# The one-hot stage of a token router: bf16 operands, eight tokens per batch innermost, the token's number in two parts

## The chip, the cores and the metric

One core of a Trainium2 chip runs the whole program in one launch. The metric is the device time of one execution in microseconds (us), as the median over several executions of the same program. TensorE (PE), VectorE (DVE), ScalarE (ACT), GpSimd (POOL) and SyncE (SP, which issues most transfers) run side by side and are ordered by semaphores alone.

## What is computed

Two transformer layers over 8192 tokens (128 sequences of 64) of 128 channels. The first layer has self-attention, attention to a second input, and a mixture of 8 experts of which each token uses 2. The second has attention and a plain MLP. The change lies between the attention and the experts of the first layer, where the reference says:

```python
router_weights = softmax(xf @ rw + rb, axis=-1)
topw, topi = top_k(router_weights, K)                 # K = 2 of E = 8
topw = softmax(topw, axis=-1)
combine = zeros((T, E)).at[arange(T)[:, None], topi].add(topw)
h = gelu(einsum('td,edf->etf', xf, w1) + b1[:, None, :], approximate=False)
eo = einsum('etf,efd->etd', h, w2) + b2[:, None, :]
out = einsum('etd,te->td', eo, combine)
```

The kernel doesn't run every expert on every token. It gives each of the 16384 pairs (token, chosen expert) a slot, sorted by expert and padded to whole tiles of 128 slots. There are NT = 136 tiles, each of one expert. The expert phase then gathers the tokens of a tile, and for that it needs a table `r.token`: for every slot (row 0 to 127 of tile 0 to 135), the number of the token that sits there.

## The kernel before

Phases follow one another with a barrier of all engines between them: constants, attention of the two blocks (to about 596 us of the span), `route_phase` (596 to 650 us), `expert_phase` (from 650 us), and the second layer.

`route_phase` (line 1995) runs in one block, each engine with its own stream:

- **Head.** POOL makes the token numbers (`toki`, `tok2`, lines 2169 to 2172) and then the softmax terms (lines 2173 to 2184). PE counts tokens per expert and ranks them (lines 2060 to 2063). DVE turns this into slots (lines 2110 to 2132), and splits each slot into its tile (slot >> 7) and its row (slot & 127), in `rowf`, for all 128 pairs (choice, token tile) of each partition.
- **One-hot stage.** It inverts the table: `ps_tok[row, tile]` is a sum over matmuls, one for each of the 128 columns of `rowf`. The stationary operand is the one-hot of the row (128 x 128), the moving operand the one-hot of the tile times the token's number (128 x 136). Columns are taken in batches of HOT = 4, so 32 batches, with HS = 4 buffers for each tile. `over_batches` (line 2035) peels the first and last four batches and loops over the rest. For each batch DVE makes `tile_eq` (line 2139) by comparing `c.num` (0 to 135 in each partition) with the tile, and `row_hot` (line 2144) by comparing it with the row. ACT multiplies `tile_eq` by the token's number into `tile_hot`, one instruction for each column of the batch (line 2094, the scale is a column of `tok2`). PE runs HOT matmuls (line 2070), all in f32. Each f32 matmul shows in the trace as two passes. Four batches before the end DVE also takes a reciprocal (line 2149) that POOL waits for.
- **Tail.** DVE computes the expert of each tile (lines 2153 to 2157), waits for the last matmul, copies `ps_tok` to `r.token` as integers (line 2159), then `r.expert` and the weights (lines 2161 to 2165). `n.clear()` clears the phase's semaphores on POOL and ends in a barrier.

SP meanwhile loads the experts' weights (lines 2048 to 2056), for which the expert phase waits. The work's order on each engine is that of the code: a wait holds all that stands behind it on its engine.

```python
dve.tensor_tensor(tile_eq[:, s], c.num[:, None, :].broadcast_to([P, HOT, NT]),
                  tile_of[:, bass.ts(b, HOT)][:, :, None].broadcast_to([P, HOT, NT]), ALU.is_equal)
```

Of the kernel before, what the change touches and what calls it, by code (L numbers as in the profile page):

```python
# [6 lines left out]
BF16 = mybir.dt.bfloat16  # L7
ALU = mybir.AluOpType
ACT = mybir.ActivationFunctionType
AX = mybir.AxisListType  # L10

P = 128
# [15 lines left out]
TT = T // P  # L28
TU = 8
NT = -(-(2 * T // P + E - 1) // TU) * TU  # L30
HOT = 4
HS = 4
HB = 4
L1, L2, L3 = 20, 44, TT - GP
# [12 lines left out]
def by_expert(a, part, first, end):  # L47

    return a[:, part].rearrange("p (e t) -> p e t", t=end - first)
# [1945 lines left out]
def route_phase(nc, c, r, tag, experts, used):  # L1995
# [4 lines left out]
    with ExitStack() as ctx:  # L2000
        n = Names(nc, ctx, tag)
        ps_rank = n.ps("ps_rank", [P, E * TT])
        ps_tot = n.ps("ps_tot", [P, E])
        ps_tok = n.ps("ps_tok", [P, NT])
        ps_e = n.ps("ps_e", [1, NT])
        w = {m: n.sb("w_" + m, [P, TT, E]) for m in ("sh", "ex", "slot", "eq")}
        half = n.sb("half", [P, TT, E // 2])
# [2 lines left out]
        cei = n.sb("cei", [P, E], I32)  # L2010
        sloti = n.sb("sloti", [P, 2, TT], I32)
        rowi = n.sb("rowi", [P, 2, 2, TT], I32)
        rowf = n.sb("rowf", [P, 2, 2, TT])
        slotf = n.sb("slotf", [P, 2, TT])
        toki = n.sb("toki", [P, 2, TT], I32)
        tok2 = n.sb("tok2", [P, 2 * TT])
        after = n.sb("after", [P, 2, E])
        past = n.sb("past", [P, 2])
        row_hot = n.sb("row_hot", [P, HS, HOT, P])
        tile_eq = n.sb("tile_eq", [P, HS, HOT, NT])  # L2020
        tile_hot = n.sb("tile_hot", [P, HS, HOT, NT])
        made, chain = n.sem("made"), n.sem("chain")
        tot_ready, rank_ready = n.sem("tot_ready"), n.sem("rank_ready")
        sh_ready, ex_ready, sum_ready, inv_ready = (n.sem("sh_ready"), n.sem("ex_ready"), n.sem("sum_ready"),
# [3 lines left out]
        tok_ready = n.sem("tok_ready")  # L2028
        sum_half, p2_ready = n.sem("sum_half"), n.sem("p2_ready")
        past_ready, expert_ready = n.sem("past_ready"), n.sem("expert_ready")  # L2030
        row_ready, tile_ready = n.sem("row_ready"), n.sem("tile_ready")
        hot_ready, hot_used = n.sem("hot_ready"), n.sem("hot_used")
        nb = 2 * TT // HOT

        def over_batches(eng, hot):


            for s in range(HS):
                hot(s, s)
            with eng.Fori(1, nb // HS - 1) as q:  # L2040
                for s in range(HS):
                    hot(q * HS + s, s)
            for s in range(HS):
                hot(nb - HS + s, s)
        with nc.Block() as block:
# [12 lines left out]
            @block.tensor  # L2058
            def _(pe):
                pe.matmul(ps_tot[:, :], c.ones[:, :], by_expert(r.upto, *COUNTED[2])[:, :, TT - L3 - 1], start=True, stop=True).then_inc(  # L2060
                    tot_ready, 1)
                pe.matmul(ps_rank[:, :], c.tri[:, :], r.both[:, :], start=True, stop=False)
                pe.matmul(ps_rank[:, :], c.ones[:, :], r.upto[:, :], start=False, stop=True).then_inc(rank_ready, 1)

                def hot(b, s):

                    pe.wait_ge(row_ready, b + 1)
                    pe.wait_ge(hot_ready, b + 1)
                    for i in range(HOT):
                        mm = pe.matmul(ps_tok[:, :], row_hot[:, s, i, :], tile_hot[:, s, i, :],  # L2070
                                       start=(isinstance(b, int) and b == 0 and i == 0),
                                       stop=(isinstance(b, int) and b == nb - 1 and i == HOT - 1))
                    mm.then_inc(hot_used, 1)
                over_batches(pe, hot)
                pe.wait_ge(past_ready, 1)
                pe.matmul(ps_e[:, 0:P], past[:, 0:1], c.ident[:, :], start=True, stop=True)
                pe.matmul(ps_e[:, P:NT], past[:, 1:2], c.ident[:, 2 * P - NT:P], start=True, stop=True).then_inc(
                    expert_ready, 1)

            @block.scalar  # L2080
            def _(act):
                act.wait_ge(sh_ready, 2)
                act.activation(w["ex"][:, :, :], w["sh"][:, :, :], ACT.Exp)
                act.activation(v["e2"][:, :], v["d2"][:, :], ACT.Exp).then_inc(ex_ready, 1)

                act.wait_ge(tok_ready, 1)

                def hot(b, s):

                    act.wait_ge(tile_ready, b + 1)  # L2090
                    if beyond(b, HS - 1):
                        act.wait_ge(hot_used, b - HS + 1)
                    for i in range(HOT):
                        ins = act.activation(tile_hot[:, s, i, :], tile_eq[:, s, i, :], ACT.Copy,
                                             scale=tok2[:, bass.ds(b * HOT + i, 1)])
                    ins.then_inc(hot_ready, 1)
                over_batches(act, hot)
                act.wait_ge(dp_ready, 1)
                act.activation(v["ed"][:, :], v["dp"][:, :], ACT.Exp).then_inc(ed_ready, 1)

            @block.vector
            def _(dve):
# [17 lines left out]
                for part, first, end in COUNTED:  # L2120
                    ins = dve.tensor_tensor(w["slot"][:, first:end, :],
                                            by_expert(ps_rank, part, first, end).rearrange("p e t -> p t e"),
                                            ce["base"][:, None, :].broadcast_to([P, end - first, E]), ALU.add)
# [9 lines left out]
                tile_of = rowf[:, 0].rearrange("p c t -> p (c t)")  # L2133
                row_of = rowf[:, 1].rearrange("p c t -> p (c t)")

                def hot(b, s):
                    if beyond(b, HS - 1):
                        dve.wait_ge(hot_ready, b - HS + 1)
                    dve.tensor_tensor(tile_eq[:, s], c.num[:, None, :].broadcast_to([P, HOT, NT]),
                                      tile_of[:, bass.ts(b, HOT)][:, :, None].broadcast_to([P, HOT, NT]),  # L2140
                                      ALU.is_equal).then_inc(tile_ready, 1)
                    if beyond(b, HS - 1):
                        dve.wait_ge(hot_used, b - HS + 1)
                    dve.tensor_tensor(row_hot[:, s], c.num[:, None, 0:P].broadcast_to([P, HOT, P]),
                                      row_of[:, bass.ts(b, HOT)][:, :, None].broadcast_to([P, HOT, P]),
                                      ALU.is_equal).then_inc(row_ready, 1)
                    if isinstance(b, int) and b == nb - HS:
                        dve.wait_ge(sum_ready, 1)
                        dve.reciprocal(v["inv"][:, :], v["sum"][:, :]).then_inc(inv_ready, 1)
                over_batches(dve, hot)  # L2150


# [3 lines left out]
                linked(dve.tensor_scalar(past[:, :], past[:, :], float(E - 1), None, ALU.min))  # L2156
                dve.tensor_copy(r.slot[:, :, :], sloti[:, :, :]).then_inc(past_ready, 1)
                dve.wait_ge(hot_used, nb)
                dve.tensor_copy(r.token[:, :], ps_tok[:, :])
                dve.wait_ge(expert_ready, 1)  # L2160
                dve.tensor_copy(r.expert[:, :], ps_e[:, :])
                dve.wait_ge(den_ready, 1)
# [3 lines left out]

            @block.gpsimd
            def _(pool):
                for i in range(2):
                    pool.iota(toki[:, i, :], [[P, TT]], base=0, channel_multiplier=1).then_inc(made, 1)  # L2170
                pool.wait_ge(made, 2)
                pool.tensor_copy(tok2[:, :], toki[:, :, :].rearrange("p c t -> p (c t)")).then_inc(tok_ready, 1)
                pool.tensor_tensor(w["sh"][:, :, :], r.lg[:, :, :], r.top1[:, :, None].broadcast_to([P, TT, E]),
                                   ALU.subtract).then_inc(sh_ready, 1)
                pool.tensor_tensor(v["d2"][:, :], r.top2[:, :], r.top1[:, :], ALU.subtract).then_inc(sh_ready, 1)

                def sums():
                    pool.wait_ge(ex_ready, 1)
                    pool.tensor_tensor(half[:, :, :], w["ex"][:, :, 0:E // 2], w["ex"][:, :, E // 2:E],
                                       ALU.add).then_inc(sum_half, 1)  # L2180
                    pool.wait_ge(sum_half, 1)
                    pool.tensor_tensor(half[:, :, 0:2], half[:, :, 0:2], half[:, :, 2:4], ALU.add).then_inc(sum_half, 1)
                    pool.wait_ge(sum_half, 2)
                    pool.tensor_tensor(v["sum"][:, :], half[:, :, 0], half[:, :, 1], ALU.add).then_inc(sum_ready, 1)
                sums()

                pool.wait_ge(inv_ready, 1)
                pool.tensor_tensor(v["p2"][:, :], v["e2"][:, :], v["inv"][:, :], ALU.mult).then_inc(p2_ready, 1)
                pool.wait_ge(p2_ready, 1)
                pool.tensor_tensor(v["dp"][:, :], v["p2"][:, :], v["inv"][:, :], ALU.subtract).then_inc(dp_ready, 1)  # L2190
                for s in used:
                    pool.sem_clear(s)
                pool.wait_ge(ed_ready, 1)
                pool.tensor_tensor(v["den"][:, :], v["ed"][:, :], c.ones[:, 0:TT], ALU.add).then_inc(den_ready, 1)
# [281 lines left out]
```

## Time and profile before

| | us |
|---|---|
| median of 3 executions | 1415.08 (1414.61 to 1416.2) |
| the profiled execution's own time | 1418.87 |
| its span, first to last instruction | 1416.9 |
| time around the span | 1.97 |
| one-hot stage: first comparison of DVE to the copy of the token table | 604.89 to 647.31, 42.42 |
| mean granted TensorE clock over the span | 0.951 of full speed |

A row of the trace's views names the line of the kernel, the engine, the operation, what it writes and reads (buffer numbers left out), the shape, and a count. "LDWEIGHTS" is the load of the stationary operand, which overlaps matmuls; ends of matmuls are modelled. A granted clock of 1.00 is 2.4 GHz and 0.50 is 1.2 GHz. What stands in brackets is the engine's idle time before the instruction and who ended it.

### The profile page before, as it was taken

To read this page: it belongs to the slowest core of one execution; us is meant where nothing else is said; L and a number is where in the kernel's file an instruction comes from. 1 tells how busy PE (TensorE), PEld (TensorE's weight loads), DVE (VectorE), ACT (ScalarE), POOL (GpSimd) and SP (SyncE) were. 2 spreads that over 40 slices of the span, in tenths; PEclk is the share of its full clock that TensorE was granted. 3 is DMA by queue.
4 is the path that set the end of the run, shared out by engine and by line. 5 is a ranking of instruction groups with operands and counts; after the bars stand their busy time and mean duration, and the time that the engine had idled before them with its cause. 6 is when DMAs were issued, how large, how long until landed. Compare 5 with 4: busy or idle time off the path is not lost. (4 is left out here: it accounts for less than half of the span.)

```text
span 1416.9 us, 60514 instructions
## 1 busy us (share of the span) xinstructions
PE 1249.8 (88%) x23142; PEld 1050.1 (74%) x23142; DVE 955.4 (67%) x2154; ACT 997.3 (70%) x2080; POOL 901.4 (64%) x1432
## 2 busy tenths in 40 slices
PE   4999999989999998787999999922898888898997
PEld 2778877777887888676999999921676676676775
DVE  3888888867788874695555555524899999864331
ACT  1777777767888884185778877713888888875553
POOL 2577777776766773205999998847677777414331
PEclk9999999999999998598999999965899999999999
DMA  4234333333222220131233223322233333111221
GB/s 123 75 107 119 117 112 111 107 91 86 87 81 82 83 66 25 52 90 29 82 84 87 80 80 80 89 68 66 66 89 90 89 89 89 44 59 54 73 67 45
DMA packets 140281, 113.91 MB, mean 80 GB/s; under 512 B 17184, under 2 KB 113952, under 8 KB 140192
## 3 DMA queue, kind: packets, MB, share of 16 engines
q1 hardware_dynamic: 131744, 95.42, 23.0%
q0 software_dynamic: 8448, 17.32, 5.1%
q8 instruction: 54, 0.88, 0.3%
q14 instruction: 35, 0.29, 0.1%
HBM read 78.55 MB, written 34.08 MB: 79 GB/s over the span
## 5 line engine op out<-in xcount | busy, mean ns | idle before, releaser
L859 DVE TENSOR_REDUCE at_mx<-at_ps_s 128x16 f32<-128x1024 f32 x128 | 156.0, 1219 | 90.9 <-PE at_ps_s L581 46.0
L792 ACT ACTIVATE at_pt<-at_ps_t 128x1024 f32<-128x1024 f32 x128 | 130.5, 1020 | 54.6 <-PE at_ps_t L602 53.8
L785 ACT ACTIVATE at_pr<-at_dd 128x1024 f32<-128x1024 f32 x128 | 135.2, 1056 | 34.6 <-DVE at_dd L867 34.6
L2266 POOL DMA_INDIRECT ex_xg<-x,ex_ti x136 | 143.5, 1055 | 24.2 <-issue 22.6
L2372 DVE COPY ex_wt<-experts 128x1156 f32 x136 | 105.0, 772 | 79.5 <-DVE ex_y L2378 76.2
L2334 ACT ACTIVATE ex_hg<-ex_ps_h,ex_wt 128x128 f32<-128x128 f32 x544 | 154.9, 377 | 1.2 <-PE ex_ps_y L2295 1.2
L867 DVE TENSOR_TENSOR at_dd<-at_ps_s,at_mx 128x1024 f32<-128x1024 f32 x128 | 153.6, 1201 | 0.1
L2286 PE MATMUL ex_ps_h<-ex_xt,ex_wt 128*128 128x128 f32 x1088 | 147.9, 279 | 1.3 <-ACT ex_xt L2326 1.0
L1933 POOL DMA_INDIRECT l_yg<-rows,l_sl x128 | 125.6, 981 | 31.8 <-issue 29.6
L602 PE MATMUL at_ps_t<-ident,at_pr 128*128 128x128 f32 x1024 | 139.1, 279 | 5.7 <-issue 3.8
L2295 PE MATMUL ex_ps_y<-ex_wt,ex_hg 128*128 128x128 f32 x1088 | 143.6, 275 | 0.4 <-ACT ex_hg L2334 0.4
L2286 PEld LDWEIGHTS ex_ps_h<-ex_xt,ex_wt 128*128 128x128 f32 x1088 | 133.5, 193 | 6.2 <-issue 3.7
L2295 PEld LDWEIGHTS ex_ps_y<-ex_wt,ex_hg 128*128 128x128 f32 x1088 | 132.3, 192 | 0.6 <-ACT ex_hg L2334 0.6
L602 PEld LDWEIGHTS at_ps_t<-ident,at_pr 128*128 128x128 f32 x1024 | 112.6, 141 | 23.6 <-issue 15.6
L616 PE MATMUL at_ps_o<-at_pt,vx 128*32 128x64 f32 x4096 | 122.8, 222 | 5.3 <-issue 3.8
L621 PE MATMUL at_ps_o<-at_pt,count 128*32 128x64 f32 x4096 | 121.9, 220 | 6.2 <-issue 6.2
L1040 POOL TENSOR_TENSOR at_rcx<-at_rc,own 128x256 f32<-128x256 f32 x64 | 39.3, 613 | 132.7 <-DVE at_rc L875 132.7
L616 PEld LDWEIGHTS at_ps_o<-at_pt,vx 128*32 128x32 f32 x4096 | 95.2, 110 | 32.4 <-ACT at_pt L792 22.0
L621 PEld LDWEIGHTS at_ps_o<-at_pt,count 128*32 128x32 f32 x4096 | 97.5, 111 | 7.0 <-issue 7.0
L1211 PEld LDWEIGHTS l_ps_s<-mlp_w,mlp_hid 128*128 128x128 f32 x512 | 67.1, 191 | 31.8 <-issue 29.6
L1031 POOL TENSOR_TENSOR at_qb<-at_qt,side 128x256 f32<-128x256 f32 x128 | 74.5, 613 | 23.9 <-ACT at_qt L765 18.3
L581 PEld LDWEIGHTS at_ps_s<-at_kb,at_qb 32*128 32x128 f32 x2048 | 65.3, 191 | 32.2 <-issue 32.2
(250 smaller groups left out, 3207.4 us busy)
## 6 DMA issues: line engine op xcount, KB each, us to landing
rows<-ex_y SPq DMA_DIRECT2D x136, 64.0 KB
x<-at_ln_out SPq DMA_DIRECT2D x32, 256.0 KB, 3.2
at_kx<-in_xt SPq DMA_DIRECT2D x16, 256.0 KB, 2.8
at_qx<-in_xt SPq DMA_DIRECT2D x16, 256.0 KB, 2.8
at_vin<-in_xt SPq DMA_DIRECT2D x16, 256.0 KB, 2.9
at_xr<-in_x SPq DMA_DIRECT2D x16, 256.0 KB, 3.0
cx<-in_ctx SPq DMA_DIRECT2D x16, 256.0 KB, 3.2
x1t<-at_xt SPq DMA_DIRECT2D x16, 256.0 KB, 3.3
```

What stands on the lines that cost most here:

```text
L602: tr = pe.transpose(ps_t[:, b, r, :], pr[:, p, r, 2 * b:2 * b + 2, :], c.ident[:, :])
L616: pe.matmul(ps_o[32 * r:32 * r + 32, SEQ * b:SEQ * b + SEQ], c.vx[:, 0, QB * h + b, r, 24 * f:24 * f + 32], pt[:, 2 * h + b // 2, b % 2, r ...
L621: mm = pe.matmul(ps_o[32 * r:32 * r + 32, GT // 2:GT // 2 + SEQ], c.count[:, b, f, :], pt[:, 2 * h + b // 2, b % 2, r, SEQ * f:SEQ * f + SEQ],
L785: act.activation(pr[:, p], dd[:, p], ACT.Exp, scale=SCALE).then_inc(p_ready, 1)
L792: act.activation(pt[:, 2 * h + p], ps_t[:, :, :, :], ACT.Copy).then_inc(pt_ready, 1)
L859: dve.tensor_reduce(mx[:, p], ps_s[:, :, 4 * p:4 * p + 4, :], AX.X, ALU.max).then_inc(mx_ready, 1)
L867: dve.tensor_tensor(dd[:, p], ps_s[:, :, 4 * p:4 * p + 4, :], mx[:, p, :, :, None].broadcast_to([P, 4, 4, SEQ]), ALU.subtract).then_inc(d_ ...
L1933: pool.indirect_dma_start(out=yg[:, a.u, choice, t, :], out_offset=None, in_=rows, in_offset=bass.IndirectOffsetOnAxis(ap=sl[:, a.u, choic ...
L2266: pool.indirect_dma_start(out=xg[:, s, :], out_offset=None, in_=x_src, in_offset=bass.IndirectOffsetOnAxis(ap=ti[:, s:s + 1], axis=0)).the ...
L2286: mm = pe.matmul(ps_h[s % HB][:, f, :], wt[:, s % HB, W1 + P * f:W1 + P * f + P], xt[:, s % HB, :], start=True, stop=True)
L2295: mm = pe.matmul(ps_y[s % 2][:, :], hg[:, s % 2, f, :], wt[:, s % HB, W2 + D * f:W2 + D * f + D], start=(f == 0), stop=(f == FC - 1))
L2334: ins = act.activation(hg[:, s % 2, f, :], ps_h[s % HB][:, f, :], ACT.Gelu, bias=wt[:, s % HB, B1 + f:B1 + f + 1])
```

## The change

All of it is in `route_phase`. The one-hots become bf16, a batch is 8 columns, and the batch's index is the innermost of every one-hot tile, so that the operands of DVE run over 8 neighbouring bf16 values and the operands of PE step by 8 elements (16 bytes). The token's number 128 * t + p (t the token tile, p the partition) is carried by two one-hots in one moving operand of 272 columns: ACT scales `tile_eq` by p (`c.tilef`, once for the whole batch), DVE multiplies it by 128 * (t + 1) (`block_of`). After the last matmul two instructions put the number together: maximum of 0 and (second half - 128), plus the first half; an empty slot stays 0. POOL makes a bf16 copy of 0 to 135, each 8 times (`numbers`), ahead of its other work.

```diff
-HOT = 4
+HOT = 8
...
-        ps_tok = n.ps("ps_tok", [P, NT])
+        ps_tok = n.ps("ps_tok", [P, 2 * NT])
...
-        rowf = n.sb("rowf", [P, 2, 2, TT])
+        rowf = n.sb("rowf", [P, 2, 2, TT], BF16)
...
-        tok2 = n.sb("tok2", [P, 2 * TT])
+        block_of = n.sb("block_of", [P, 2 * TT], BF16)
+        numbers = n.sb("numbers", [P, NT, HOT], BF16)
+        past_tok = n.sb("past_tok", [P, NT])
...
-        row_hot = n.sb("row_hot", [P, HS, HOT, P])
-        tile_eq = n.sb("tile_eq", [P, HS, HOT, NT])
-        tile_hot = n.sb("tile_hot", [P, HS, HOT, NT])
+        row_hot = n.sb("row_hot", [P, HS, P, HOT], BF16)
+        tile_eq = n.sb("tile_eq", [P, HS, NT, HOT], BF16)
+        tile_hot = n.sb("tile_hot", [P, HS, 2 * NT, HOT], BF16)
...
+        block_ready = n.sem("block_ready")
...
                     pe.wait_ge(row_ready, b + 1)
+                    pe.wait_ge(block_ready, b + 1)
                     pe.wait_ge(hot_ready, b + 1)
                     for i in range(HOT):
-                        mm = pe.matmul(ps_tok[:, :], row_hot[:, s, i, :], tile_hot[:, s, i, :],
+                        mm = pe.matmul(ps_tok[:, :], row_hot[:, s, :, i], tile_hot[:, s, :, i],
...
-                act.wait_ge(tok_ready, 1)
...
-                    for i in range(HOT):
-                        ins = act.activation(tile_hot[:, s, i, :], tile_eq[:, s, i, :], ACT.Copy,
-                                             scale=tok2[:, bass.ds(b * HOT + i, 1)])
-                    ins.then_inc(hot_ready, 1)
+                    act.activation(tile_hot[:, s, 0:NT, :], tile_eq[:, s, :, :], ACT.Copy,
+                                   scale=c.tilef[:, 0:1]).then_inc(hot_ready, 1)
...
+                dve.wait_ge(tok_ready, 2)
+
                 def hot(b, s):
...
-                    dve.tensor_tensor(tile_eq[:, s], c.num[:, None, :].broadcast_to([P, HOT, NT]),
-                                      tile_of[:, bass.ts(b, HOT)][:, :, None].broadcast_to([P, HOT, NT]),
+                    dve.tensor_tensor(tile_eq[:, s], numbers[:, :, :],
+                                      tile_of[:, None, bass.ts(b, HOT)].broadcast_to([P, NT, HOT]),
                                       ALU.is_equal).then_inc(tile_ready, 1)
...
-                    dve.tensor_tensor(row_hot[:, s], c.num[:, None, 0:P].broadcast_to([P, HOT, P]),
-                                      row_of[:, bass.ts(b, HOT)][:, :, None].broadcast_to([P, HOT, P]),
+                    dve.tensor_tensor(row_hot[:, s], numbers[:, 0:P, :],
+                                      row_of[:, None, bass.ts(b, HOT)].broadcast_to([P, P, HOT]),
                                       ALU.is_equal).then_inc(row_ready, 1)
+                    dve.wait_ge(tile_ready, b + 1)
+                    dve.tensor_tensor(tile_hot[:, s, NT:2 * NT, :], tile_eq[:, s],
+                                      block_of[:, None, bass.ts(b, HOT)].broadcast_to([P, NT, HOT]),
+                                      ALU.mult).then_inc(block_ready, 1)
...
                 dve.wait_ge(hot_used, nb)
-                dve.tensor_copy(r.token[:, :], ps_tok[:, :])
+                linked(dve.tensor_scalar(past_tok[:, :], ps_tok[:, NT:2 * NT], float(-P), 0.0, ALU.add, ALU.max))
+                dve.tensor_tensor(r.token[:, :], past_tok[:, :], ps_tok[:, 0:NT], ALU.add)
...
-                for i in range(2):
-                    pool.iota(toki[:, i, :], [[P, TT]], base=0, channel_multiplier=1).then_inc(made, 1)
-                pool.wait_ge(made, 2)
-                pool.tensor_copy(tok2[:, :], toki[:, :, :].rearrange("p c t -> p (c t)")).then_inc(tok_ready, 1)
+                pool.tensor_copy(numbers[:, :, :], c.num[:, :, None].broadcast_to([P, NT, HOT])).then_inc(tok_ready, 1)
+                pool.iota(toki[:, :, :], [[0, 2], [P, TT]], base=P, channel_multiplier=0).then_inc(made, 1)
+                pool.wait_ge(made, 1)
+                pool.tensor_copy(block_of[:, :], toki[:, :, :].rearrange("p c t -> p (c t)")).then_inc(tok_ready, 1)
```

## Rows read from the trace of the kernel before

**Rows 1.** Stretches: us, busy PE, PEld, DVE, ACT, POOL; PE clock, DMA share, GB/s.

```profile
604.00:608.00 4.00, 0.84 (x4) 0.87 (x5) 3.90 (x9) 2.29 (x8) 0.00 (x0) 0.50 1.18 278
608.00:612.00 4.00, 4.00 (x28) 4.00 (x28) 4.00 (x8) 3.89 (x13) 0.00 (x0) 0.75 1.19 292
612.00:640.00 28.00, 26.43 (x186) 22.64 (x185) 28.00 (x46) 28.00 (x92) 0.00 (x0) 1.00 0.05 11
```

**Rows 2.** Groups of instructions, 604.5 to 648.9 us: count, busy us, mean ns, idle before.

```profile
L2094 ACT ACTIVATE rt_tile_hot<-rt_tile_eq,rt_tok 128x136 f32<-128x136 f32 x128 | 39.7, 395 | 7.4 <-DVE rt_tile_eq L2139 7.3
L2070 PE MATMUL rt_ps_tok<-rt_tile_hot,rt_row_hot 128*128 128x136 f32 x256 | 37.7, 294 | 9.5 <-ACT rt_tile_hot L2094 7.8
L2139 DVE TENSOR_TENSOR rt_tile_eq<-num,rt_rowf 128x544 f32<-128x544 f32 x32 | 22.9, 717 | 0.0
```

**Rows 3.** Instructions in order of time, steady part: start us, us, instruction.

```profile
611.68 30.00 ACT L2094 ACTIVATE rt_tile_hot<-rt_tile_eq,rt_tok 128x136 f32<-128x136 f32 x97
...
614.79 0.71 DVE L2139 TENSOR_TENSOR rt_tile_eq<-num,rt_rowf 128x544 f32<-128x544 f32 x1
615.43 0.68 DVE L2144 TENSOR_TENSOR rt_row_hot<-num,rt_rowf 128x512 f32<-128x512 f32 x1
...
616.03 0.71 DVE L2139 TENSOR_TENSOR rt_tile_eq<-num,rt_rowf 128x544 f32<-128x544 f32 x1
```

**Rows 4.** Instructions in order of time, the stage's start.

```profile
604.89 0.73 DVE L2139 TENSOR_TENSOR rt_tile_eq<-num,rt_rowf 128x544 f32<-128x544 f32 x1
...
607.16 5.08 PE L2070 MATMUL rt_ps_tok<-rt_tile_hot,rt_row_hot 128*128 128x136 f32 x30 [7.12 <-ACT rt_tile_hot L2094]
```

**Rows 5.** Instructions in order of time, the stage's end.

```profile
645.15 0.16 DVE L2153 TENSOR_TENSOR rt_after<-tilef,rt_ce_end 128x16 f32<-128x16 f32 x1
645.35 0.17 DVE L2155 TENSOR_REDUCE rt_past<-rt_after 128x2 f32<-128x16 f32 x1
...
647.31 0.30 DVE L2159 CAST token<-rt_ps_tok 128x136 uint32<-128x136 f32 x1 [1.33 <-PE rt_ps_tok L2070]
```

**Rows 6.** Groups by shape on DVE, 579 to 592 us: contiguous and strided reads.

```profile
L979 DVE TENSOR_TENSOR both<-m 128x352 f32<-128x352 f32 x1 | 0.8, 795 | 0.0
...
L968 DVE TENSOR_TENSOR m<-at_dd,at_v_key 128x192 f32<-128x192 f32 x2 | 0.7, 358 | 0.1
...
L968 DVE TENSOR_TENSOR m<-at_dd,at_v_key 128x128 f32<-128x128 f32 x2 | 0.6, 292 | 0.1
...
L979 DVE TENSOR_TENSOR both<-m 128x128 f32<-128x128 f32 x1 | 0.4, 388 | 0.0
```

**Rows 7.** Page, costliest groups: a copy by DVE.

```profile
L2372 DVE COPY ex_wt<-experts 128x1156 f32 x136 | 105.0, 772 | 79.5 <-DVE ex_y L2378 76.2
```

**Rows 8.** Groups by shape on ACT and POOL, 596 to 600 us.

```profile
L2083 ACT ACTIVATE rt_w_ex<-rt_w_sh 128x512 f32<-128x512 f32 x1 | 0.6, 629 | 17.5 <-POOL rt_v_d L2175 17.5
...
L2172 POOL CAST rt_tok<-rt_toki 128x128 f32<-128x128 int32 x1 | 0.3, 289 | 0.1
...
L2084 ACT ACTIVATE rt_v_e<-rt_v_d 128x64 f32<-128x64 f32 x1 | 0.2, 239 | 0.0
```

**Rows 9.** Groups by shape on PE, whole span: the trace's bf16 matmuls.

```profile
L588 PE MATMUL at_ps_s<-hide,pick 32*128 32x512 bf16 x128 | 13.2, 390 | 0.0
...
L588 PE MATMUL at_ps_s<-hide,pick 32*128 32x256 bf16 x128 | 9.6, 277 | 0.0
```

**Rows 10.** Instructions in order of time, the phase's head on POOL and DVE.

```profile
596.66 1.07 POOL L2173 TENSOR_TENSOR rt_w_sh<-lg,top 128x512 f32<-128x512 f32 x1
596.85 0.91 DVE L2112 CAST rt_cei<-rt_ce_rows 128x8 int32<-128x8 f32 x1
...
600.16 0.82 DVE L2121 TENSOR_TENSOR rt_w_slot<-rt_ps_rank,rt_ce_base 128x352 f32<-128x352 f32 x3 [1.29 <-PE rt_ps_rank L2063]
```

**Rows 11.** Instructions in order of time, the phase's end.

```profile
648.44 0.22 DVE L2165 TENSOR_TENSOR weight<-rt_v_ed,weight 128x64 f32<-128x64 f32 x1
650.83 1.28 ACT L2358 ACT_TABLE_LOAD   x1 [4.71 <-PEq L84]
```

## The prediction

> **What bounds the kernel now.** I read the stretches first. From 612 to 640 us DVE is busy 28.00 of 28.00 us and ACT 28.00 of 28.00, PE 26.43 at a granted clock of 1.00, and the transfers have all but stopped [rows 1]. So the loads of the experts' weights are over by 612 us, 35 us before the stage ends: an earlier end of the stage meets no late load. The groups then name the work: ACT's 128 scalings take 39.7 us, DVE's 32 tile comparisons 22.9 (the 32 row comparisons stand beside them), PE's 256 passes 37.7 [rows 2]. The order of time gives the pace. A batch of four columns takes DVE 616.03 - 614.79 = 1.24 us, of which 0.64 is the tile comparison (544 values) and 0.60 the row comparison (512). ACT takes 30.00 / 97 = 0.309 us for a scaling, 1.237 for four [rows 3]. Both engines are full at the same pace, and neither alone can be relieved with profit. The stage runs from DVE's first comparison at 604.89 [rows 4] to the copy of the token table at 647.31 [rows 5]: 42.42 us, of which 32 x 1.24 = 39.7 are the batches. Everything after it waits at a barrier, so a microsecond saved here is a microsecond of the kernel.
>
> **ACT.** 128 scalings of 136 values become 16 of 1088. From 64 values (239 ns) to 512 (629 ns) a value costs 0.87 ns [rows 8]; by that line 136 values cost 302 ns, and L2094 takes 395 [rows 2], so the scale read per partition adds 0.09 us. One scaling of 1088: 0.63 + 576 x 0.00087 + 0.09 = 1.22 us in a batch of eight. ACT drops from bound to two thirds busy.
>
> **DVE.** A batch of eight has three two-source instructions, of 1088, 1024 and 1088 bf16 values. No bf16 two-source instruction stands in the trace. Upper bound: the f32 slope, (358 - 292) / 64 = 1.03 ns a value [rows 6], hence 0.64 + 544 x 1.03 ns = 1.20, 0.60 + 512 x 1.03 ns = 1.13 and 1.20, together 3.53 us. Lower bound: half the slope, since 1088 bf16 values are the same bytes as 544 f32 ones: 0.64 + 0.60 + 0.64 = 1.88 us. Nearest is a copy: 1156 f32 values in 772 ns [rows 7], under 0.67 ns a value, so DVE does pass more than a value in 1.03 ns when one source leaves it room. I take the lower bound: the bytes read and written are those of now, and the copy shows that bytes, not values, can set DVE's pace. The Trainium skill, "VectorE: DVE Perf Modes", section "The perf-mode tier table", gives bf16 tensor_tensor twice the f32 rate; no row here shows it, and by it the sum is the one I take.
>
> The new wait ahead of the product (for the tile comparison of the same batch) holds the product, the next batch's comparisons, and PE behind them. The tile comparison lasts 0.71 us but the row comparison starts 0.64 after it [rows 3], so it has ended long before the product's turn: I cost it at nothing. If it did hold the engine until the row comparison had ended, each batch would lose that 0.08 overlap and the 0.04 us gap of linked instructions (645.35 - 645.31 [rows 5]): 16 x 0.12 = 1.9 us.
>
> 16 x 1.88 = 30.1 us replace 32 x 1.238 = 39.6. The remaining 0.66 us up to L2153 (645.15 - 604.89 - 39.6 [rows 4, 5]) are the reciprocal and what it disturbs, and stay. DVE's batches end at 604.89 + 30.1 + 0.66 = 635.65.
>
> **PE.** 256 f32 passes become 128 bf16 matmuls of 272 columns, 34,816 columns. bf16 without a step costs (390 - 277) / 256 = 0.44 ns a column [rows 9]; the load of the weights lies beside it, as now. But every column now lies 16 bytes from the next, and no matmul of the trace that streams many columns reads so. What a step can cost is shown by DVE: L979 reads with a step of 32 bytes and pays (795 - 388) / 224 = 1.82 ns a value, where L968 pays 1.03 [rows 6], 1.76 times as much. For PE that gives three prices: the same factor, 0.78 ns; the same addition of 0.79 ns, 1.23; the same time for each value, 1.82. Bounds: 0.44 and 1.82. I take the factor, 0.78, because the two engines' prices without a step differ already (1.03 and 0.44 ns), so that a factor carries over sooner than a time, and because it is nearest to the bf16 row. A batch then costs PE 8 x 272 x 0.78 = 1.70 us, under DVE's 1.88. PE begins like now two microseconds after DVE, 606.95, at the lower clock of 1.2 GHz (0.50 up to 608, 0.75 to 612 [rows 1]), which loses it about 1.5 us once.
>
> At 0.78 PE is hidden but for its last batch: DVE and ACT hand over at about 635.85, the last eight matmuls take 1.70 and 0.17 us of latency (390 - 512 x 0.44), and the additional instruction of the tail costs 0.30 + 0.04 (L2159's duration and a link [rows 5]). Token table: 638.06 instead of 647.31, -9.25 us. At 0.44 it would be 637.3, -10.0.
>
> **Head.** POOL makes `numbers` ahead of its other work: 1088 values at up to 289 / 128 = 2.26 ns [rows 8], 2.5 us at most, then `block_of`. DVE needs both at 604.89 and has them by 599.5. The softmax terms come up to 2.5 us later; their reader, the reciprocal, stands at about 628. DVE's cast L2112 lasted 0.91 us beside POOL's L2173 and ended with it (597.76 and 597.73 [rows 10]), so a longer POOL instruction may hold DVE again; the cover is the 1.29 us that DVE waits for the rank before L2121 [rows 10]. Cost 0, at most 1.2.
>
> One more semaphore is cleared at the end. The way from DVE's last instruction (648.66) to ACT's first of the next phase (650.83 [rows 11]) is 2.2 us for 21 of them and the barrier, so 0.1 us at most: I take 0.05.
>
> **Sum.** -9.2 us. Against the profiled execution, 1418.87 - 9.2 = 1409.7; the median of the runs is 3.8 lower than that execution, 1415.08 - 9.2 = 1405.9. This case's own range: 0.44 to 0.84 ns a column with the small bounds, 1403.5 to 1408. At 0.84 PE reaches DVE's pace.
>
> **Rivals.**
>
> *PE becomes the bound, slower.* If PE paces the stage, the token table stands at 606.95 + 1.5 + 34,816 columns x price + 0.17 + 0.34. The result is the old one at 1.10 ns a column. At 1.23 it is +4.5 us, 1419.6; at 1.82 it is +25 us, 1440. For it: L979 shows that a step costs time in each value [rows 6]. Against it: the row is of another engine, and its factor of 1.76 would stay hidden on PE. The Trainium skill, "SBUF — State Buffer", section "Door 1: The DMA port swizzle", speaks against this change: memory lines are 16 bytes, full bandwidth wants two hits on a line, and every crossing pays. Here every column is a new line; L979's rows agree that crossing costs. Chance of over 0.2% slower by it 0.25. Prices between 0.84 and 1.02 (-9 to -2.8 us) 0.05, and 1.02 to 1.18, where nothing can be told, 0.08.
>
> *DVE gets no double rate; it doesn't do what it says.* Then 16 x 3.53 = 56.5 us of batches stand for 39.6: +16.9, less PE's shorter tail: about +16.5, 1431.5. For it: no row shows a two-source instruction beyond 1.03 ns a value. Against: the copy's rate [rows 7]. Chance 0.08.
>
> *Small costs pile up.* The wait on DVE (1.9) and the head (1.2) both come: -6, 1409. It lies in the faster side; 0.04.
>
> **Numbers.** Forecast 0.50. Faster by over 0.2% (2.8 us, about what a measurement of this kernel can tell from no change): 0.50 + 0.05 + 0.04 = 0.59; within: 0.08; slower: 0.25 + 0.08 = 0.33. The range from 1403.5 to 1432.5 holds the forecast, the middle prices, PE at about 1.2 and DVE at the single rate, and leaves out PE at 1.8 ns a column, some 0.17.
>
> **What would show it.** Right: DVE's three instructions near 0.71, 0.68 and 0.71 us; a batch every 1.88 us; ACT about 1.2 us in each; PE idle between batches; first comparison to token table near 33 us. Wrong: comparisons of 1.2 us (DVE at the single rate); or DVE idle in each batch until PE has used a buffer, with matmuls 0.3 us or more apart (the step); or a stretch after the stage that got longer. If the stage shrinks as said and the median doesn't move, something behind the barrier took it back.

## The result, and the profile after

The kernel became slower: a median of 1436.97 us (1431.92 to 1438.27, seven runs) against 1415.01 (1411.92 to 1416.2, eight runs of the kernel before), a ratio of 1.0152 with a 95% interval of 1.0137 to 1.0168. The forecast was 1405.9 and its range ended at 1432.5. The case that came is the rival that the range had left out: PE as the bound, at its upper price.

The profiled execution after took 1434.79 us with a span of 1433.0 (before: 1418.87 and 1416.9). The two profiled executions differ by 16 us and the medians by 22, because parts that the change doesn't touch differ between executions: the stage starts 1.7 us earlier in this one, and from ACT's table load after the stage to the end of the span pass 761.5 us, where before it was 766.1. So the stage is compared by its own length. From DVE's first comparison to the write of the token table it now takes 668.03 - 603.21 = 64.82 us, where it took 42.42 [rows 4, 5]: +22.4 us, close to the difference of the medians (22.0).

The groups of the stage by shape after the change (window 600 to 680 us; count, busy us, mean ns, and the idle time ahead with who ended it):

```profile
L2074 PE MATMUL rt_ps_tok<-rt_tile_hot,rt_row_hot 128*128 128x272 bf16 x128 | 62.3, 666 | 7.1 <-DVE rt_tile_hot L2151 7.1
L2096 ACT ACTIVATE rt_tile_hot<-rt_tile_eq,tilef 128x1088 bf16<-128x1088 bf16 x16 | 19.3, 1203 | 36.4 <-PE rt_ps_tok L2074 26.8 <-DVE rt_tile_eq L2142 9.6
L2074 PEld LDWEIGHTS rt_ps_tok<-rt_tile_hot,rt_row_hot 128*128 128x128 bf16 x128 | 18.6, 146 | 51.4 <-issue 42.8 <-DVE rt_row_hot L2147 8.6
L2151 DVE TENSOR_TENSOR rt_tile_hot<-rt_tile_eq,rt_block_of 128x1088 bf16<-128x1088 bf16 x16 | 11.5, 718 | 0.0
L2142 DVE TENSOR_TENSOR rt_tile_eq<-rt_numbers,rt_rowf 128x1088 bf16<-128x1088 bf16 x16 | 11.4, 715 | 0.0
L2147 DVE TENSOR_TENSOR rt_row_hot<-rt_numbers,rt_rowf 128x1024 bf16<-128x1024 bf16 x16 | 11.0, 690 | 18.8 <-PE rt_ps_tok L2074 18.7
```

Read beside the rows of the kernel before, the ends have changed places. There DVE and ACT were full [rows 1] and PE waited for ACT [rows 2]. Now the idle time of DVE (18.7 us) and of ACT (26.8) ends at PE's matmuls, and PE waits for others only once, for its first operands (7.1). Of PE's two columns of numbers the busy time is the one to use: 62.3 us for 128 matmuls are 0.487 us apiece. The 666 ns are one matmul from start to modelled end, overlapping the next.

The stretches say the same (us, then busy PE, PEld, DVE, ACT, POOL, granted clock, DMA share, GB/s):

```profile
604.00:608.00 4.00, 2.69 (x6) 0.93 (x7) 4.00 (x7) 2.66 (x3) 0.00 (x0) 0.50 1.20 290
608.00:640.00 32.00, 32.00 (x67) 9.63 (x66) 19.03 (x30) 11.74 (x10) 0.00 (x0) 0.50 0.11 28
640.00:660.00 20.00, 20.00 (x42) 6.00 (x41) 8.29 (x16) 4.96 (x5) 1.32 (x3) 0.50 0.00 1
```

PE is busy throughout, DVE and ACT are not, and the granted clock, which stood at 1.00 from 612 us on in [rows 1], stays at 0.50 (1.2 GHz) all the way. That makes two suspects for PE's price: the step of 16 bytes, and the low clock. The order of time shows the pace and the wait (start us, us, instruction, idle before):

```profile
603.21 0.73 DVE L2142 TENSOR_TENSOR rt_tile_eq<-rt_numbers,rt_rowf 128x1088 bf16<-128x1088 bf16 x1
...
605.09 0.72 DVE L2142 TENSOR_TENSOR rt_tile_eq<-rt_numbers,rt_rowf 128x1088 bf16<-128x1088 bf16 x1
...
605.31 2.59 PE L2074 MATMUL rt_ps_tok<-rt_tile_hot,rt_row_hot 128*128 128x272 bf16 x5 [7.05 <-DVE rt_tile_hot L2151]
...
616.96 0.15 PEld L2074 LDWEIGHTS rt_ps_tok<-rt_tile_hot,rt_row_hot 128*128 128x128 bf16 x1 [0.34 <-issue]
617.17 1.20 ACT L2096 ACTIVATE rt_tile_hot<-rt_tile_eq,tilef 128x1088 bf16<-128x1088 bf16 x1 [2.57 <-PE rt_ps_tok L2074]
617.28 0.69 DVE L2147 TENSOR_TENSOR rt_row_hot<-rt_numbers,rt_rowf 128x1024 bf16<-128x1024 bf16 x1 [1.93 <-PE rt_ps_tok L2074]
617.45 0.14 PEld L2074 LDWEIGHTS rt_ps_tok<-rt_tile_hot,rt_row_hot 128*128 128x128 bf16 x1 [0.34 <-issue]
...
667.70 0.30 DVE L2166 TENSOR_SCALAR rt_past_tok<-rt_ps_tok 128x136 f32<-128x136 f32 x1 [13.43 <-PE rt_ps_tok L2074]
668.03 0.30 DVE L2167 TENSOR_TENSOR token<-rt_past_tok,rt_ps_tok 128x136 uint32<-128x136 f32 x1
...
671.48 1.28 ACT L2366 ACT_TABLE_LOAD   x1 [17.90 <-PEq L84]
```

As long as buffers are free, DVE makes a batch in 605.09 - 603.21 = 1.88 us, the forecast pace. Once the four buffers are full it stands up to 1.93 us in a batch until PE has used one. PE starts a matmul every 0.49 us (616.96, 617.45), and DVE waits 13.43 us for the last ones.

### The profile page after: what moved, and what is told of

Its sections match the earlier page's. It is cut to its first block and busy times, and to the rows that moved or that the text cites. A ratio compares the mean times of both kernels' runs of the same rounds, so it can differ in the third digit from the quotient of the medians.

```text
span 1433.0 us, 59920 instructions
## 1 busy us (share of the span) xinstructions
PE 1270.3 (89%) x23014; PEld 1032.4 (72%) x23014; DVE 948.2 (66%) x2139; ACT 977.9 (68%) x1968; POOL 902.5 (63%) x1432
## 5 line engine op out<-in xcount | busy, mean ns | idle before, releaser
L2274 POOL DMA_INDIRECT ex_xg<-x,ex_ti x136 | 139.8, 1028 | 24.2 <-issue 22.6
```

The costliest lines, as they stand in the source:

```text
L2274: pool.indirect_dma_start(out=xg[:, s, :], out_offset=None, in_=x_src, in_offset=bass.IndirectOffsetOnAxis(ap=ti[:, s:s + 1], axis=0)).the ...
```

## The experiments

Three theories were put against each other at first. **S**: stepping from column to column in the moving operand costs PE a fixed time for each column. **W**: what costs is the stationary operand, which steps by 16 bytes too, so that its load is no longer hidden. **C**: the low clock alone does it, the step being nearly free. Later came **L**: what costs is not the step as such but each new 16-byte line of the memory, and **L2**: this price is the same for every engine that reads.

**Moving operand packed, then the stationary, then both.** The bytes in the buffers stay as the changed kernel writes them; only PE reads them in another order, as neighbours without a step ("packed"). The last two instructions stay, and the first of them still reads the sums, but the token table becomes the numbers 0 to 135. The results of these three kernels are therefore not the reference's, and the expert phase gathers other tokens, so the length of the stage is what to compare, rather than the whole time.

```diff
-mm = pe.matmul(ps_tok[:, :], row_hot[:, s, :, i], tile_hot[:, s, :, i],
+mm = pe.matmul(ps_tok[:, :], row_hot[:, s, :, i], tile_hot[:, s].rearrange("p n i -> p (n i)")[:, 2 * NT * i:2 * NT * (i + 1)],
...
-linked(dve.tensor_scalar(past_tok[:, :], ps_tok[:, NT:2 * NT], float(-P), 0.0, ALU.add, ALU.max))
-dve.tensor_tensor(r.token[:, :], past_tok[:, :], ps_tok[:, 0:NT], ALU.add)
+linked(dve.tensor_scalar(past_tok[:, :], ps_tok[:, NT:2 * NT], 0.0, 0.0, ALU.mult, ALU.max))
+dve.tensor_tensor(r.token[:, :], past_tok[:, :], c.num[:, :], ALU.add)
```

> The changed kernel, but each matmul reads its moving operand as 272 neighbouring values of the same buffer, without a step; the stationary operand keeps its step of 16 bytes. What it reads is then not one column's one-hot, so the token table is replaced by the numbers 0 to 135 and the output is not the reference's. Theory S (a step of 16 bytes in the moving operand costs a fixed time for each column): matmuls come 0.12 us apart at 2.4 GHz or 0.23 us at 1.2 GHz instead of 0.486, PE idles between batches, DVE paces the stage with 1.88 us a batch, first comparison to token table about 33 us. Theory W (the load of the stationary operand with a step is what is not hidden): still 0.35 us or more apart, 50 us or more. Theory C (the low clock alone): 0.486 apart as long as the clock is 1.2 GHz, stage 64 us.

The second packs the stationary operand instead, `row_hot[:, s].rearrange("p n i -> p (n i)")[:, P * i:P * (i + 1)]`, with the moving one left as it was:

> The other half: the stationary operand is read as 128 neighbouring values, the moving operand keeps its step of 16 bytes. The token table is replaced by the numbers 0 to 135, so the output is not the reference's. Theory S: no change, matmuls 0.486 us apart, stage about 64 us. Theory W: 0.35 us or less apart, stage at most 48 us. Theory C: no change.

and the third packs both:

> Both operands without a step; the token table is replaced by the numbers 0 to 135, so the output is not the reference's. Theory S: as with the moving operand alone, stage about 33 us; if it is clearly faster on PE than that kernel, the stationary operand's step costs something too. Theory C: 0.486 us apart at 1.2 GHz.

One run each, with the kernel before at 1416.7 on the same chip. With the moving operand packed the kernel took 1401.4 us and the stage 632.46 - 600.12 = 32.34; its matmuls in order of time:

```profile
615.30 0.91 PEld L2074 LDWEIGHTS rt_ps_tok<-rt_tile_hot,rt_row_hot 128*128 128x128 bf16 x8 [0.89 <-DVE rt_row_hot L2147]
615.33 1.12 PE L2074 MATMUL rt_ps_tok<-rt_tile_hot,rt_row_hot 128*128 128x272 bf16 x8 [0.67 <-DVE rt_tile_hot L2151]
```

With the stationary operand packed alone it took 1433.0 us and the stage 64.08:

```profile
616.31 0.13 PEld L2074 LDWEIGHTS rt_ps_tok<-rt_tile_hot,rt_row_hot 128*128 128x128 bf16 x1 [0.35 <-issue]
616.79 0.13 PEld L2074 LDWEIGHTS rt_ps_tok<-rt_tile_hot,rt_row_hot 128*128 128x128 bf16 x1 [0.35 <-issue]
617.27 0.13 PEld L2074 LDWEIGHTS rt_ps_tok<-rt_tile_hot,rt_row_hot 128*128 128x128 bf16 x1 [0.35 <-issue]
```

With both packed it took 1400.38 us and the stage 32.30; this is a stretch of that run, in the columns of the stretches above:

```profile
610.00:626.00 16.00, 9.50 (x71) 6.39 (x72) 16.00 (x27) 9.76 (x9) 0.41 (x1) 1.00 0.00 1
```

W falls. Packing the stationary operand brings a matmul from 0.487 to 0.48 us and no further. Packing the moving one brings eight matmuls into 1.12 us, and the stage back under DVE, which is busy 16.00 of 16.00 us. Loads of the stepped stationary operand last 146 ns, packed ones 126 (both under the low clock), and lie beside matmuls either way. In the first run eight loads of the stepped operand lie within 0.91 us, 0.11 us for each 128 columns. But with the moving operand packed the clock is at 1.00 as well, so S and C both still stand.

**The clock raised ahead of the stage.** Eight f32 matmuls that nobody reads go in between the ranks and the first one-hot, so that PE meets the stage at its upper clock.

```diff
+ps_warm = n.ps("ps_warm", [P, E * TT])
...
+for i in range(8):
+    pe.matmul(ps_warm[:, :], c.tri[:, :], r.both[:, :], start=True, stop=True)
```

> The changed kernel with eight f32 matmuls of 512 contiguous columns (into a spare bank that nobody reads) in PE's idle time between the ranks and the one-hot stage, so that the stage begins with the granted clock at 2.4 GHz. Theory S: matmuls 0.486 us apart from the first, at either clock, and the clock falls again during the stage, since it was no cause. Theory C: about 0.24 us apart as long as the clock is 2.4 GHz, and if it stays there the stage is DVE's, 33 us.

1437.23 us, stage 64.83. Stretches of this run, then its first matmuls in order of time:

```profile
600.00:604.00 4.00, 3.92 (x10) 1.54 (x9) 3.86 (x9) 1.20 (x1) 0.00 (x0) 1.00 1.21 275
604.00:608.00 4.00, 4.00 (x9) 1.17 (x8) 4.00 (x8) 2.41 (x2) 0.00 (x0) 0.85 1.20 291
608.00:612.00 4.00, 4.00 (x9) 1.17 (x8) 3.90 (x8) 2.53 (x3) 0.00 (x0) 0.50 0.66 158
```

```profile
603.75 0.21 PEld L2077 LDWEIGHTS rt_ps_tok<-rt_tile_hot,rt_row_hot 128*128 128x128 bf16 x2 [0.88 <-DVE rt_row_hot L2150]
...
604.26 0.15 PEld L2077 LDWEIGHTS rt_ps_tok<-rt_tile_hot,rt_row_hot 128*128 128x128 bf16 x1 [0.30 <-issue]
...
604.75 0.14 PEld L2077 LDWEIGHTS rt_ps_tok<-rt_tile_hot,rt_row_hot 128*128 128x128 bf16 x1 [0.34 <-issue]
...
605.23 0.15 PEld L2077 LDWEIGHTS rt_ps_tok<-rt_tile_hot,rt_row_hot 128*128 128x128 bf16 x1 [0.34 <-issue]
```

C falls. The one-hot's matmuls begin at 603.78 under a clock of 1.00 and are 0.49 us apart from the first. Then the clock falls to 0.50 under them and the distance stays the same: 4.00 us hold nine matmuls at 0.85 and nine at 0.50. A price in nanoseconds that neither level of the clock moves is not set by PE's clock; the packed run has shown that it lies in the reading of the moving operand. The low clock came after these matmuls had begun at their full length, so it is not the cause of that length. Why the clock is granted low while the records show PE busy all the time stays open.

**Fewer bytes between columns.** A batch keeps its eight columns, but they are stored in groups of IN with the group innermost, so that PE steps by 2 x IN bytes and DVE runs over IN neighbours. This form computes the whole result. With IN = 4:

```diff
-row_hot = n.sb("row_hot", [P, HS, P, HOT], BF16)
-tile_eq = n.sb("tile_eq", [P, HS, NT, HOT], BF16)
-tile_hot = n.sb("tile_hot", [P, HS, 2 * NT, HOT], BF16)
+row_hot = n.sb("row_hot", [P, HS, HOT // IN, P, IN], BF16)
+tile_eq = n.sb("tile_eq", [P, HS, HOT // IN, NT, IN], BF16)
+tile_hot = n.sb("tile_hot", [P, HS, HOT // IN, 2 * NT, IN], BF16)
...
-mm = pe.matmul(ps_tok[:, :], row_hot[:, s, :, i], tile_hot[:, s, :, i],
+mm = pe.matmul(ps_tok[:, :], row_hot[:, s, i // IN, :, i % IN], tile_hot[:, s, i // IN, :, i % IN],
...
+def spread(a, b, size):
+    return a[:, bass.ts(b, HOT)].rearrange("p (g i) -> p g i", i=IN)[:, :, None, :].broadcast_to(
+        [P, HOT // IN, size, IN])
...
-dve.tensor_tensor(tile_eq[:, s], numbers[:, :, :],
-                  tile_of[:, None, bass.ts(b, HOT)].broadcast_to([P, NT, HOT]),
+dve.tensor_tensor(tile_eq[:, s], numbers[:, None, :, :].broadcast_to([P, HOT // IN, NT, IN]),
+                  spread(tile_of, b, NT),
```

> The changed kernel with the same batch of eight and the same instructions, but laid out as two groups of four columns: four columns innermost, so that PE's step is 8 bytes and DVE's run is four neighbours. The result is the reference's. If the price is one for each 16-byte line that the moving operand enters (two columns now share one): 272 x 0.9 ns = 0.24 us for a matmul, 1.96 us a batch, about DVE's pace, stage 34 to 36 us, 7 us faster than the kernel before, near 1408 us. If the price is one for each step that is not a neighbour, whatever its size: 0.486 us as with eight innermost, stage 64 us, near 1437 us. DVE at its double rate in both: 0.71, 0.68, 0.71 us.

and the same with IN = 2:

> The same with four groups of two columns: PE's step is 4 bytes, DVE's run two neighbours. The result is the reference's. Price for each 16-byte line (four columns share one): 0.45 ns a column or the plain rate of the clock, matmuls 0.12 to 0.23 us, PE hidden, DVE's 1.88 us a batch sets the stage, 33 us, 9 us faster than the kernel before, near 1406 us. Price for each step that is not a neighbour: 0.486 us, near 1437 us. If DVE falls to the single rate with runs of two: comparisons of 1.2 us, stage about 59 us, near 1431 us.

Groups of four: 1402.17 us (1401.58 to 1403.57, four runs) against 1414.09 (1410.37 to 1416.5, seven runs), ratio 0.9919 (0.9899 to 0.9938), stage 33.85 us. The group of its matmuls, and a stretch:

```profile
L2075 PE MATMUL rt_ps_tok<-rt_tile_hot,rt_row_hot 128*128 128x272 bf16 x128 | 31.4, 424 | 7.0 <-DVE rt_tile_hot L2156 7.0
```

```profile
610.00:630.00 20.00, 20.00 (x84) 9.60 (x83) 20.00 (x33) 12.72 (x11) 1.33 (x2) 1.00 0.00 1
```

Groups of two: 1401.87 us (1399.7 to 1403.89, four runs), ratio 0.9914 (0.9892 to 0.9937), stage 634.64 - 601.55 = 33.09 us. A stretch of this run, then instructions in order of time:

```profile
610.00:630.00 20.00, 11.66 (x84) 7.20 (x81) 20.00 (x33) 12.72 (x11) 1.32 (x2) 1.00 0.00 0
```

```profile
614.66 0.72 DVE L2147 TENSOR_TENSOR rt_tile_eq<-rt_numbers,rt_rowf 128x1088 bf16<-128x1088 bf16 x1
...
616.54 0.72 DVE L2147 TENSOR_TENSOR rt_tile_eq<-rt_numbers,rt_rowf 128x1088 bf16<-128x1088 bf16 x1
...
616.76 1.12 PE L2075 MATMUL rt_ps_tok<-rt_tile_hot,rt_row_hot 128*128 128x272 bf16 x8 [0.67 <-DVE rt_tile_hot L2156]
```

At 8 bytes, two columns to a 16-byte line, a matmul starts every (634.36 - 603.62) / 127 = 0.242 us (first and last load of the stationary operand), 0.89 ns a column: half of 1.79. Both PE and DVE are then busy 20.00 of 20.00 us. At 4 bytes eight matmuls take 1.12 us, as packed: the step has become free. One price for each line gives both: 1.79 ns shared by two columns is 0.89 and by four 0.45, which is no more than the packed rate of 0.44. At this step DVE alone sets the pace at 1.88 us a batch, and PE is busy 11.66 us of 20. The stage shrinks by 42.42 - 33.09 = 9.33 us, as much as the forecast had expected of the change itself (9.25). Both versions beat the kernel before and the changed one. Their medians are some 12 us under the kernel before on that chip, and the interval of the ratio allows 9 to 15; what lies beyond the stage's 9.3 is within the scatter of the runs.

**Distance or line?** The tile's columns are padded from 8 to 12 values, a step of 24 bytes.

```diff
-tile_hot = n.sb("tile_hot", [P, HS, 2 * NT, HOT], BF16)
+tile_hot = n.sb("tile_hot", [P, HS, 2 * NT, HOT + 4], BF16)
...
-act.activation(tile_hot[:, s, 0:NT, :], tile_eq[:, s, :, :], ACT.Copy,
+act.activation(tile_hot[:, s, 0:NT, 0:HOT], tile_eq[:, s, :, :], ACT.Copy,
...
-dve.tensor_tensor(tile_hot[:, s, NT:2 * NT, :], tile_eq[:, s],
+dve.tensor_tensor(tile_hot[:, s, NT:2 * NT, 0:HOT], tile_eq[:, s],
```

> The changed kernel with the moving operand's buffer at a pitch of 12 bf16 values instead of 8, so that its columns lie 24 bytes apart; everything else and the result stay. If PE pays for each new 16-byte line that it enters (theory L): still one line for each column, matmuls 0.486 us apart as with 16 bytes, stage 64 to 65 us. If it pays by the distance between columns: 1.5 times as much, 0.73 us, stage about 96 us.

1433.11 us with the kernel before at 1412.14, stage 64.42. Its loads in order of time:

```profile
615.06 0.14 PEld L2074 LDWEIGHTS rt_ps_tok<-rt_tile_hot,rt_row_hot 128*128 128x128 bf16 x1 [0.34 <-issue]
615.54 0.15 PEld L2074 LDWEIGHTS rt_ps_tok<-rt_tile_hot,rt_row_hot 128*128 128x128 bf16 x1 [0.34 <-issue]
...
616.02 0.14 PEld L2074 LDWEIGHTS rt_ps_tok<-rt_tile_hot,rt_row_hot 128*128 128x128 bf16 x1 [0.33 <-issue]
```

0.48 us apart, so 1.77 ns a column at 24 bytes against 1.79 at 16. Between these two steps distance doesn't count: a column that begins a new line pays once.

**The same step on DVE and ACT.** After their batches each of the two engines reads 272 values of the one-hot three times, at steps of 8, 4 and 1 elements, into a spare tile.

```diff
+for k, step in enumerate((8, 4, 1)):
+    stepped = run[:, 0:2 * NT * step].rearrange("p (n i) -> p n i", i=step)[:, :, 0]
+    act.activation(spare[:, 1, k, :], stepped, ACT.Copy)
...
+    dve.tensor_tensor(spare[:, 0, k, :], stepped, stepped, ALU.add)
```

> The changed kernel, with three additions on DVE and three copies on ACT of 272 bf16 values into a spare f32 tile that nobody reads, at the end of their batches, where both wait for PE. The source is the moving operand's buffer at steps of 16, 8 and 2 bytes; the result stays the reference's. Theory L2 (a new 16-byte line costs any reader about 1.8 ns, unless it takes more from the line meanwhile): DVE 272 values at 16 bytes 1.8 ns each, about 0.55 us, at 8 and 2 bytes 1.04 ns each, about 0.35 us; ACT 0.5 us more or less at 16 bytes against 0.42 us at 8 and 2 bytes. If the price is PE's own, DVE and ACT show the same time at all three steps. If steps over neighbours cost on DVE whatever their size, 8 bytes is as slow as 16. The stage itself does not change, 64 to 65 us, since the additions stand where DVE and ACT have nothing to do.

The view of the spare tile's instructions (shortest, middle and longest ns), then the first of each in order of time, which are those of 16 bytes:

```profile
L2105 ACT ACTIVATE rt_spare<-rt_tile_hot x3: 416/457/698, 650.2 to 651.2; 128x272 f32<-128x272 bf16 x3
L2170 DVE TENSOR_TENSOR rt_spare<-rt_tile_hot x3: 428/428/646, 650.2 to 651.2; 128x272 f32<-128x272 bf16 x3
```

```profile
650.22 0.70 ACT L2105 ACTIVATE rt_spare<-rt_tile_hot 128x272 f32<-128x272 bf16 x1 [0.15 <-DVE rt_tile_hot L2158]
650.23 0.65 DVE L2170 TENSOR_TENSOR rt_spare<-rt_tile_hot 128x272 f32<-128x272 bf16 x1
```

At 16 bytes DVE pays (646 - 428) / 272 = 0.80 ns a value on top of the 1.03 of [rows 6]: 1.83 ns. ACT pays (698 - 416) / 272 = 1.04 on top of the 0.87 of [rows 8]: 1.9 ns. PE's 1.79 stands beside them, as L2 expected. The times of whole instructions had been expected lower, 0.55 us on DVE and about 0.5 on ACT, where 0.65 and 0.70 came: 272 values at 1.8 ns are 0.49 us, and what an instruction costs besides comes on top. At 8 bytes DVE pays nothing (428 ns again) and ACT 0.15 ns a value, while PE still pays 0.45 over its packed 0.44. One price for each line would give about that, as an estimate from these numbers: two values at the packed pace take DVE 2.06 ns, longer than a line, and ACT 1.74, a little less. Each of these prices rests on one instruction, and the 16-byte one is the first of its row on both engines. For DVE the rows of L979 give the same price with a step of 32 bytes (1.82 ns [rows 6]); for ACT nothing else was run.

## Why the prediction was wrong, step by step

**PE's price: the step that failed.** The prediction had bounds of 0.44 and 1.82 ns a column and three ways to carry L979's rows over to PE, and took "the factor, 0.78". Measured are 1.79 ns, the third way ("the same time for each value, 1.82"). The row it used was the right one, the conversion was not. Its reasons were that the prices of the two engines without a step differ already, so that a factor carries over sooner than a time, and that 0.78 lay nearest to the bf16 row. The runs show the reverse: reading a new 16-byte line takes 1.77 to 1.9 ns for PE's moving operand, for DVE and for ACT alike, whatever their pace on packed data; neither the step (16 or 24 bytes) nor PE's granted clock moves it. An engine that needs 1.03 ns a value anyway sees it as a factor of 1.76; PE at 0.44 sees a factor of 4. The prediction's objection that the factor "would stay hidden on PE" had it the wrong way round: the faster reader has less to hide it behind. That the same price on three engines comes from one cause in the memory they share is argued from this agreement, not shown. And it isn't a price of every read: at 1.79 ns the load of 128 stepped columns, each on a line of its own, would take 0.23 us; the records show 146 ns, and eight such loads within 0.91 us where the moving operand was packed. Why the stationary operand escapes the price stays open.

**The rival's sum held, but for the clock.** It put the token table at 606.95 + 1.5 + 34,816 columns x price + 0.17 + 0.34. With 1.79 that is 671.3, +24.0 us; measured +22.4. Without the 1.5 us for the lower clock it is +22.5. The 1.5 us were priced from matmuls that run at the clock's pace, and matmuls held up by their reads lose nothing by it, as the run with the raised clock shows. The prediction took 2.4 GHz from 612 us on; 1.2 GHz was granted throughout, and that too cost nothing.

**The chance and the range.** The case got 0.25, and its upper price was left out of the range with some 0.17. The time per value and the factor had the same two rows behind them; nothing in the trace set one above the other, and the upper end belonged in the range.

**The lines of 16 bytes.** The Trainium skill, "SBUF — State Buffer", section "Door 1: The DMA port swizzle", was cited against the change: lines of 16 bytes, two hits on each for full bandwidth. On one new line for every value PE's moving operand, DVE and ACT bear it out. The same section of the Trainium skill counts a step of 8 bf16 values, this change's, as free; there the measurement decides, 1.79 ns a column against 0.44 packed. With two values to a line the traces bear it out for DVE (428 ns as packed) and nearly for ACT (457 against 416), but PE still takes 0.89 ns a column instead of 0.44; there too the measurement decides, and PE wanted four bf16 columns to a line (the step of 4 bytes).

**DVE: right.** 715, 690 and 718 ns where 0.71, 0.68 and 0.71 us stood, and 1.88 us for a batch that waits for nobody. The double rate is there, and the rival without it is out; by the Trainium skill, "VectorE: DVE Perf Modes", section "The perf-mode tier table", bf16 gets it, and the trace agrees: 1088 bf16 values in 715 ns where 544 f32 ones took 717 [rows 2].

**ACT and the new wait on DVE: right.** One scaling takes 1203 ns (1.22 forecast). The wait ahead of the product costs nothing: the 1.88 us hold it.

**Head and tail.** The way from PE's first instruction of the phase to the first comparison is 9.16 us where it was 8.87: +0.3, inside the 0 to 1.2 forecast. POOL's `numbers` took 1.09 us, under the 2.5 allowed; a DVE instruction beside POOL's 1.07 us one is long again, as in [rows 10]:

```profile
594.05 1.09 POOL L2177 CAST rt_numbers<-num 128x1088 bf16<-128x1088 f32 x1 [21.88 <-POOLq L483]
...
595.65 1.07 POOL L2181 TENSOR_TENSOR rt_w_sh<-lg,top 128x512 f32<-128x512 f32 x1
595.75 1.01 DVE L2116 TENSOR_TENSOR_SCAN rt_ce_end<-ones,rt_ce_tiles 128x8 f32<-128x8 f32 x1
```

The tail's extra instruction took 668.03 - 667.70 = 0.33 us (0.34). From the write of the token table to ACT's table load pass 3.45 us, where it was 3.52 [rows 5, 11]: the additional semaphore doesn't show.

## What to carry to other kernels

A layout that gives one engine neighbouring values can give another a step, so the operand is priced at both its readers; here groups of two kept DVE's double rate and made PE's step free, and turned +22 us into a gain. When a row of one engine has to stand for another, ask what its excess is made of: here the cost of a new line carried over as a time, and hurt the fastest reader most. Where two conversions of one row lie on different sides of no change, both belong in the range.

## What was not expected of the hardware

The granted clock fell from 1.00 to 0.50 under matmuls that the records show as filling PE's time (busy 4.00 of 4.00 us from 604 us on, with the raised clock), and stayed there for the stage; with steps of 8 and 4 bytes it stood at 1.00 in the stretch shown. A DVE instruction on runs of only two bf16 values, its other operand repeated over a middle dimension, keeps the double rate: 713 ns for 1088 values in the groups of two, against 715 in runs of eight. And the step in the stationary operand, the same 16 bytes, cost a matmul under 2% (0.487 against 0.48 us).
